# A transposed mask: TensorE transposes in the first hop, or DMA transposes within SBUF in the last

### Which function is being tuned?

```python
# layer 0: Chebyshev hops over adj (given twice, as A1 and A2), then a projection
h = relu(layernorm(x))
x1 = einsum('bnf,nw->bwf', h, A);  x2 = 2 * einsum('bnf,nw->bwf', x1, A) - h     # for A1 and A2
x = x + relu(concat([h, x1, x2, x1', x2']) @ Theta1 + bias)
# layer 1: attention over the edges of adj
h = relu(layernorm(x)) @ w
e = leaky_relu((h @ a_src)[:, :, None] + (h @ a_dst)[:, None, :], 0.2)
e = where(adj > 0, e, -inf)          # the mask
x = x + softmax(e, axis=-1) @ h
```

### What does the change do?

The mask is made by VectorE in the last hop (that of tile 0 at the end of the hop before) and not in the first. The TensorE transposes, ScalarE's copies, GpSimd's stores and the scratch tensor in HBM are gone. In the last hop SyncE issues, where it loaded a tile of the stored mask, four DMA transposes from `mask` to `mt`, one for each quarter. VectorE waits for the transpose of a quarter before it writes the next tile's mask into the same buffer.

```diff
-        z = sb("z", [P, 2, NT, W], F32R)
-        z_hi, z_lo = z[:, 0], z[:, 1]
+        with nc.sbuf_tensor("z", [P, 2, NT, W], F32R) as z:
+            z_hi, z_lo = z[:, 0], z[:, 1]
+
+        mt = sb("mt", [P, NT, N], BF16)
...
-        mt = z[:, :, :, :].rearrange("p a t w -> p (a t w)").bitcast(BF16).rearrange("p (k n) -> p k n", k=NT)
...
# SyncE
+            def turn_mask(w):
+
+                for q in range(Q):
+
+                    wait_alone(sp, mask_ready, w * Q + (q + 1), passed)
+                    sp.dma_start_transpose(mt[:, w, KQ * P * q:KQ * P * (q + 1)].rearrange("c (k p) -> c k p", k=KQ),
+                                           mask[:, q, :]).then_inc(mask_turned[q], DMA)
...
                             sp.wait_ge(chunk_used, (tile_no(1, 0, NT - 1) + 2) * Q)
-                            for mask_stored in mask_out:
-                                sp.wait_ge(mask_stored, NT * Q // 2 * DMA)
-
-                        sp.dma_start(mt[:, w, :], mt_dram[w]).then_inc(mt_first if isinstance(i, int) and i == 0 else mt_in, DMA)
+                        turn_mask(w)
...
# GpSimd
-            with pool.Fori(0, NT) as w:
-                for q in range(Q):
-
-                    pool.wait_ge(mask_copied, w * Q + (q + 3))
-                    pool.dma_start(mt_dram[w, :, KQ * P * q:KQ * P * (q + 1)],
-                                   mask_t[:, q % 2, :]).then_inc(mask_out[q % 2], DMA)
...
# ScalarE
-            def turned(w, q):
-
-
-                act.wait_ge(mask_turned, w * Q + (q + 1 + Q))
-                wait(act, mask_out[q % 2], w * (Q // 2 * DMA) + q // 2 * DMA)
-                nc.scalar.activation(mask_t[:, q % 2, :], ps_m[q % 2], ACT.Copy).then_inc(mask_copied, 1)
...
                         high(tile_no(half, 0, w) + 1, q)
-                        if half == 0:
-                            turned(w, q)
...
# VectorE: low
                 if w is not None:
 
-                    dve.wait_ge(mask_turned, w * Q + (q + 1))
+                    wait(dve, mask_turned[q], w * DMA)
                     nc.vector.tensor_scalar(mask[:, q, :], a_raw[:, q, :], 0.0, None, ALU.is_gt).then_inc(mask_ready, 1)
...
# VectorE: first hops, then second hops
-                        low(tile_no(half, 0, w) + 1, q, w + 1 if half == 0 and not is_last(w, 1) else None)
+                        low(tile_no(half, 0, w) + 1, q, 0 if half == 1 and is_last(w, 1) else None)
...
+                    after = w + 1 if half == 1 else None
                     if not last:
-                        low(tile_no(half, 1, w) + 1, 0)
+                        low(tile_no(half, 1, w) + 1, 0, after)
                     if later:
                         norms(job_c(half, w - 1), sc)
...
-                        dve.wait_ge(mt_first, 2 * DMA)
+                        for turned in mask_turned:
+                            dve.wait_ge(turned, 2 * DMA)
...
-                    dve.wait_ge(mt_in, (NT - 2) * DMA)
+                    for turned in mask_turned:
+                        dve.wait_ge(turned, NT * DMA)
...
# TensorE
-                        if half == 0:
-                            if first and q == 0:
-
-                                pe.wait_ge(evacuated, job_a(0, NT - 1) + 3)
-                                pe.wait_ge(z1_staged, NT + 2)
-
-                            pe.wait_ge(mask_ready, w * Q + (q + 1))
-                            pe.wait_ge(mask_copied, w * Q + (q + 1))
-                            for kk in range(KQ):
-                                last = nc.tensor.transpose(ps_m[q % 2][:, P * kk:P * (kk + 1)],
-                                                           mask[:, q, P * kk:P * (kk + 1)], ident16[:, :])
-                            last.then_inc(mask_turned, 1)
```

More of the change, by code:

```diff
@@ L64, in wait, with layers @@
         eng.wait_ge(sem, value)
-def layers(nc, wide, x, adj, theta, bias, gw, a_src, a_dst, z_dram, mt_dram, x1_dram, g_dram, ds_dram, pad_dram, out):
+def layers(nc, wide, x, adj, theta, bias, gw, a_src, a_dst, z_dram, x1_dram, g_dram, ds_dram, pad_dram, out):
     ctx = ExitStack()
@@ L105, in layers @@
         mask = sb("mask", [P, Q, KQ * P], BF16)
-        mask_t = sb("mask_t", [P, 2, KQ * P], BF16)
         ident = sb("ident", [P, P])
-        ident16 = sb("ident16", [P, P], BF16)
         t_cat = sb("t_cat", [P, 3, D])
@@ L125, in layers @@
         PS_G = (6, 7)
-        ps_m = [ps[:, 6 + e, 0:KQ * P // 2].bitcast(BF16) for e in range(2)]
         g0 = sb("g0", [P, NT, GE])
@@ L176, in layers @@
         ds_out = sem("ds_out")
-        mt_first = sem("mt_first")
-        mt_in = sem("mt_in")
         g_out = sem("g_out")
@@ L191, in layers @@
         mask_ready = sem("mask_ready")
-        mask_turned = sem("mask_turned")
-        mask_copied = sem("mask_copied")
-        mask_out = [sem(f"mask_out{e}") for e in range(2)]
+        mask_turned = [sem(f"mask_turned{q}") for q in range(Q)]
         g_in = [sem(f"g_in{e}") for e in range(2)]
@@ L516, in factor @@
                                      scale=SLOPE - 1).then_inc(t_ready, 1)
-            for ring in (h_ready, ht_ready, z1_staged, mask_copied):
+            for ring in (h_ready, ht_ready, z1_staged):
                 act.sem_inc(ring, 2)
@@ L797, in _ @@
             nc.vector.memset(eps_t[:, :], EPS).then_inc(set_up, 1)
-            dve.wait_ge(ident_ready, 2)
-            nc.vector.tensor_copy(ident16[:, :], ident[:, :]).then_inc(set_up, 1)
             def ahead(i, u):
@@ L823, in _ @@
             nc.vector.tensor_tensor(t_cat[:, 1, :], th[:, 1, :], th[:, 3, :], ALU.add).then_inc(set_up, 1)
-            dve.wait_ge(set_up, 3)
+            dve.wait_ge(set_up, 2)
             nc.vector.tensor_tensor(t_cat[:, 2, :], th[:, 0, :], t_cat[:, 0, :], ALU.subtract).then_inc(set_up, 1)
-            dve.wait_ge(set_up, 5)
+            dve.wait_ge(set_up, 4)
             nc.vector.tensor_scalar(t_cat[:, 0, :], t_cat[:, 0, :], 2.0, None, ALU.mult).then_inc(set_up, 1)
             ahead(0, 2)
-            quads(dve, step, lambda: [low(0, q, 0) for q in range(Q)])
+            quads(dve, step, lambda: [low(0, q) for q in range(Q)])
             stage_z0(NT - 1, 1, 1, NT // 2 - 1)
@@ L862, in hop2 @@
                     if not last:
-                        low(tile_no(half, 1, w) + 1, 1)
+                        low(tile_no(half, 1, w) + 1, 1, after)
                     if half == 0:
@@ L869, in hop2 @@
                     if not last:
-                        low(tile_no(half, 1, w) + 1, 2)
-                        low(tile_no(half, 1, w) + 1, 3)
-                    else:
-                        dve.wait_ge(mt_first, 2 * DMA)
+                        low(tile_no(half, 1, w) + 1, 2, after)
+                        low(tile_no(half, 1, w) + 1, 3, after)
+                    else:
+                        for turned in mask_turned:
+                            dve.wait_ge(turned, 2 * DMA)
                         dve.wait_ge(chunk_used, tile_no(1, 1, w) * Q + Q + 2)
@@ L998, in _ @@
             pe.sem_inc(chunk_used, Q)
-            pe.sem_inc(mask_turned, Q)
             pe.wait_ge(ident_ready, 2)
@@ L1009, in _ @@
             transposes(0, 0, PS_T[0])
-            pe.wait_ge(set_up, 6)
+            pe.wait_ge(set_up, 5)
             quads(pe, step)
@@ L1066, in _ @@
                 if half == 0:
-                    pe.wait_ge(set_up, 7)
+                    pe.wait_ge(set_up, 6)
                     nc.tensor.matmul(ps[:, PS_Z2[0], 0:2], w_t, a_cols, start=True, stop=True).then_inc(w_done, 1)
-                    pe.wait_ge(mask_copied, NT * Q + 2)
                 for s in range(2):
@@ L1074, in _ @@
                     if half == 0 and s == 0:
-                        pe.wait_ge(set_up, 8)
+                        pe.wait_ge(set_up, 7)
                 pairs(pe, hop2, 1)
@@ L1260, in build @@
     z_dram = nc.dram_tensor("z_scratch", (2, 2, NT, P, W), F32).ap()
-    mt_dram = nc.dram_tensor("mask_scratch", (NT, P, N), BF16).ap()
     x1_dram = nc.dram_tensor("x1_scratch", (2, NT, P, W), F32).ap()
@@ L1265, in build @@
     with nc.sbuf_tensor("wide", [P, 1], I32) as wide:
-        layers(nc, wide, x, adj, theta, bias, gw, a_src, a_dst, z_dram, mt_dram, x1_dram, g_dram, ds_dram, pad_dram, out)
+        layers(nc, wide, x, adj, theta, bias, gw, a_src, a_dst, z_dram, x1_dram, g_dram, ds_dram, pad_dram, out)
         layer1_wide(nc, wide, adj, x1_dram, g_dram, ds_dram, out)
```

### What does the profiler show before the change?

How to read it: one execution, slowest core, us unless ns; L and a number is a source line. 1 busy time by engine, 2 the same in 40 slices (tenths; PEclk the granted TensorE clock), 3 DMA queues, 4 the chain that set the end, 5 groups by cost and what they waited for, 6 DMA issues and landing times. The chain is left out here.

```text
span 1377.2 us, 25618 instructions
## 1 busy us (share of the span) xinstructions
PE 1341.3 (97%) x8709; PEld 1191.4 (87%) x8709; DVE 809.5 (59%) x1585; ACT 436.1 (32%) x935; POOL 120.8 (9%) x220
## 2 busy tenths in 40 slices
PE   5899999999999999999989999999999999999997
PEld 5887777788888888888868888899999999999997
DVE  4844444455556554343344455478777877777774
ACT  5843333345555553222233433310120101201011
POOL 1221111101111110000000000010000000000000
PEclk9999999999999999999999999999999999999999
DMA  5564554555556544344546766640303303033001
GB/s 150 185 202 150 154 155 149 161 175 185 178 188 194 179 163 153 122 122 121 177 128 203 222 215 199 209 164 1 123 23 101 112 11 123 10 112 99 24 32 31
DMA packets 233370, 185.99 MB, mean 135 GB/s; under 512 B 10416, under 2 KB 210000, under 8 KB 232304
## 3 DMA queue, kind: packets, MB, share of 16 engines
q1 hardware_dynamic: 217984, 135.88, 33.0%
q0 software_dynamic: 15344, 49.57, 9.6%
HBM read 134.81 MB, written 50.61 MB: 135 GB/s over the span
## 5 line engine op out<-in xcount | busy, mean ns | idle before, releaser
L989 PE MATMUL ps<-g,wt 128*128 128x129 f32 (+1 forms) x4096 | 462.0, 276 | 0.0
L989 PEld LDWEIGHTS ps<-g,wt 128*128 128x128 f32 x4096 | 460.2, 192 | 1.7 <-DVE wt L741 0.2
L637 DVE TENSOR_TENSOR a_lo<-a_raw,a_hi 128x512 fp32r<-128x512 f32 x256 | 176.3, 690 | 277.2 <-ACT a_hi L460 276.4
L460 ACT ACTIVATE a_hi<-a_raw 128x512 fp32r<-128x512 f32 x256 | 160.6, 630 | 427.6 <-PE ps L976 416.4
L974 PE MATMUL ps<-u,a_hi 128*128 128x512 f32 x512 | 209.8, 410 | 6.0 <-DVE a_lo L637 5.2
L974 PE MATMUL ps<-z,a_hi 128*128 128x512 f32 x512 | 205.1, 401 | 0.0
L976 PE MATMUL ps<-u,a_lo 128*128 128x512 f32 x512 | 202.9, 396 | 0.0
L975 PE MATMUL ps<-u,a_hi 128*128 128x512 f32 x512 | 202.4, 395 | 0.0
L975 PE MATMUL ps<-z,a_hi 128*128 128x512 f32 x512 | 199.6, 390 | 0.0
L976 PE MATMUL ps<-z,a_lo 128*128 128x512 f32 x512 | 199.4, 390 | 0.0
L741 DVE SCALAR_TENSOR_TENSOR wt<-a_raw,rq,z 128x2048 f32<-128x2048 f32 x64 | 149.4, 2350 | 41.3 <-PE ps L989 41.3
(11 more groups left out here) (81 smaller groups left out, 838.7 us busy)
## 6 DMA issues: line engine op xcount, KB each, us to landing
a_raw<-in_adj SPq DMA_DIRECT2D x256, 256.0 KB, 2.7
xt<-in_x SPq DMA_DIRECT2D x64, 256.0 KB, 4.1
z_scratch<-z_st POOLq DMA_DIRECT2D x64, 256.0 KB, 2.6
zin<-z_scratch SPq DMA_DIRECT2D x64, 256.0 KB, 2.8
g_scratch<-g_st POOLq DMA_DIRECT2D x32, 260.0 KB, 2.4
g<-g_scratch SPq DMA_DIRECT2D x8, 1040.0 KB, 6.9
mask_scratch<-mask_t POOLq DMA_DIRECT2D x64, 128.0 KB, 2.3
x_scratch<-xt POOLq DMA_DIRECT2D x32, 256.0 KB, 4.4
```

Of the source, the lines that this page charges most:

```text
L460: nc.scalar.activation(a_hi[:, q].rearrange("p k c -> p (k c)"), a_raw[:, q, :], ACT.Copy).then_inc(hi_ready, 1)
L637: nc.vector.tensor_tensor(a_lo[:, q].rearrange("p k c -> p (k c)"), a_raw[:, q, :], a_hi[:, q].rearrange("p k c -> p (k c)").bitcast(F32), ...
L989: last = nc.tensor.matmul(ps[:, t // PER, col:col + GC], wt[:, u, P * t:P * (t + 1)], g[e][:, jj * NW + u, 0:GC], start=opens, stop=True, ...
```

### How fast was the old version?

| | |
|---|---|
| time, median of 3 runs | 1380.06 us (1378.0 to 1380.24) |
| span of the profiled execution | 1377.2 us (its own time is not listed apart from the span) |
| granted TensorE clock, mean | 0.995 of full speed |
| busy share of the span | PE 97%, VectorE 59%, ScalarE 32%, GpSimd 9% |
| 80 to 272 us (first hop) | PE busy 191.1 of 192.0 us, DMA engines 52% |
| 500 to 664 us (first hop, second half) | PE busy 162.6 of 164.0 us, DMA engines 42% |
| 700 to 895 us (last hop) | PE busy 189.8 of 195.0 us, DMA engines 63% |
| mask operation on VectorE, 128x512, x64 | median 0.426 us |
| mask copy out of PSUM on ScalarE, x64 | median 0.577 us |
| mask store of 128 KB, x64 | lands a median 2.3 us after its issue |

### What was expected?

TensorE was taken to bound the kernel in both stages the change touches. The sum was 1380 - 18.6 (first-hop transposes) + 27 (last-hop stalls) = 1388 us, range 1363 to 1425.

### What happened to the run time?

Change in run time: +1.2%.

The changed kernel takes 1397.38 us (median of 4, 1389.29 to 1398.68), the kernel before beside it 1379.68 us: a ratio of 1.012, 95% interval 1.0095 to 1.0144. It is slower by about 17 us. Its profiled execution took 1398.68 us with a span of 1397.0 us, 19.8 us longer than the span before.

What follows compares the result with a forecast made beforehand.

Steps and rivals of the forecast that it cites:

- The gain of the first hop: First hop: four bf16 transposes leave TensorE behind each of 64 chunks, 0.29 us per block, saving 18.6 us.
- The stall: Last hop: VectorE's normalisation waits behind the mask's transpose, landing after 4 us; TensorE loses 1.9 us in 14 tiles, 27 us.
- The way to the other side: Last hop: transpose lands within 2.5 us, stall under half a microsecond per tile, about 1366 us; faster overall given 0.37.
- A queue held up by slow transposes: Last hop, SyncE's queue: slow transposes hold it up, costing more than the 1407 us of a 5.3 us landing.

### Why was the prediction right in its direction and near in its time?

The main cause of the measured outcome: in the last hop VectorE waits for the DMA transpose of a quarter before it may overwrite that quarter's mask. Behind this wait stands its share of the normalisation, without which TensorE can't go on. The wait (52.7 us in 14 tiles) reached TensorE as 29.3 us of idle time, and it brought the clock down, for another 15.2 us of busy time. These 44.5 us outweigh the 25.4 us that the first hop and the start became shorter. With a second mask buffer (and, to make room, the zeros at the kernel's end moved), the kernel took 1352.2 us instead of 1397.4. With the wait kept and the normalisation moved ahead of it, it took 1353.3 us.

- **The gain of the first hop** was given as 18.6 us, 64 blocks of four transposes at 0.29 us. It measured 25.4 us. A tile went from 12.1 to 10.9 us, 1.23 us for four blocks, or 0.31 per block: 19.7 us for 16 tiles. The other 5.7 us lie before the end of the first tile and were not in the sum. TensorE's waits show 4.0 of them. Its first matmul starts at 12.7 us instead of 14.3, for VectorE no longer waits at the start for the identity from which it made a bf16 copy; with that wait put back the first matmul started at 14.1 us. Its next long wait for h, before 40 us, fell from 3.35 to 2.0 us, by a cause that was not tested. And in the first tile TensorE had waited 1.0 us for the mask's copy and for z. The remaining 1.7 us were not traced to a cause.
- **The stall** was given as 1.9 us in each of 14 tiles, 27 us. It measured 29.3 us in 14 tiles, 2.1 us each. The guess under it, 4 us from issue to landing behind three other transfers, measured 4.2 us. Issued ahead of two of them, the same transpose landed in 2.8 us, and a plain copy in the old place in 3.9. The mechanism and the size were right, though the 4 us were picked between two other transfers' times and not worked out.
- **The clock** is the term that was left out. The sum counted stalls as idle time only, but matmuls behind them ran at half the rate: 0.43 us apart where it is 0.23. Over the last hop TensorE was busy 202.7 us for what took 187.5, at a mean granted clock of 0.93 instead of 0.99. The 6.8 us of gain that the sum also missed made up for less than half of these 15.2 us, and the stall was 2.3 us longer than forecast; so 1397 us were measured and not 1388. That the two errors had opposite signs was luck: with the gain sized right, the forecast would have been about 7 us further off.
- **The way to the other side**, a transpose that lands within some 2.5 us and leaves 1366 us, was a real one. Issued 1.4 us earlier and landing after 2.8 us, it left 1.5 us of stall in the whole hop, and the kernel took 1354.3 us. The price given for it was too high by about 12 us, mostly because the gain of the first hop was undersized and the half microsecond of stall per tile did not remain.
- **A queue held up by slow transposes** was named as the way to more than 1407 us. The transposes do hold SyncE, 1.2 us each and 5.6 us in a tile, where a plain copy takes 0.49 us. That cost nothing: with two mask buffers TensorE had no idle time in the last hop with the same transposes.

The Trainium skill, "Advanced Engine Details and Errata", section "X-Bar Transpose (TRN2)", says that a transposing DMA is as fast as a regular one. By the landing in the same place the traces nearly agree, 4.2 us against 3.9. SyncE's time for the issue, which that section does not mention, is not the same, 1.20 us against 0.49. The difference was not free here: with plain copies in place of the transposes the kernel took 1381.0 us against 1397.4.

### What carries over to other kernels?

An asynchronous transfer that reads a single buffer puts a wait into the engine that refills the buffer, and that wait holds up everything behind it in that engine's order, the critical work too. Before a wait is put into an engine, look at which of its later results the limiting engine needs next and how much time is to spare there (here 2 us); then use a second buffer, put that work ahead of the wait, or issue the transfer first in its queue. Each of the three alone gave the full gain here, 1352 to 1354 us against 1397. To issue a DMA early, compute, and wait for its semaphore late is also a rule of the Trainium skill, "DMA: Bandwidth & Descriptors", section "Rules for kernel authors"; these runs agree: the earlier issue took 1354.3 us, the work put ahead of the wait 1353.3.

### What did the runs show of the hardware?

- TensorE stalled for about 2 us (1.45 to 3.44) in each of 14 tiles, most of which took 14 to 17 us. Behind eight of the 14 stalls the granted clock was lower for a stretch: behind the one that ended at 812 us the matmuls ran at the 1.2 GHz level for some 3 us and then at 2.4 GHz again. Behind the other six the clock stayed up. The length of the stall does not tell them apart: of two stalls of 1.94 us, the one that ended at 782.9 us was not followed by a slow stretch and the one that ended at 875.4 us was. Without the stalls, the three variants of 1352 to 1354 us had a mean clock of 0.99 to 1.00 over this hop. The slow stretches made the stalls dearer by half: 29.3 us idle, 15.2 us of slower work. The four timed executions of the changed kernel fit this: the shortest, 1389.3 us, had a mean clock of 0.990 over the whole execution, the other three, 1397.1 to 1398.7 us, had 0.985.
- The landing of a 128 KB transfer within SBUF depended more on its place in SyncE's queue (2.8 us ahead of two loads, 4.2 us behind them) than on whether it transposes (3.9 or 4.2 us).
